# Own rows of the input loaded first, over two queues, and used alone by the first matmuls

**Profile.** One profiled execution on the slowest core, in us unless ns is written; L12 is line 12 of the kernel. 1 busy time (PEld: TensorE's weight loads), 2 busy tenths in 40 slices (PEclk: granted clock), 3 DMA queues, 4 the chain that ended last, 5 costly groups with the idle time before them and its releaser, 6 DMA issues.

```text
span 298.5 us, 5470 instructions; the slowest of 8 cores (295.7 to 298.5 us)
## 1 busy us (share of the span) xinstructions
PE 289.3 (97%) x1832; PEld 263.2 (88%) x1832; DVE 217.3 (73%) x477; ACT 185.6 (62%) x383; POOL 165.2 (55%) x180
## 2 busy tenths in 40 slices
PE   7797999999999999999999999999999999999995
PEld 7696999888998989898989898989898989898994
DVE  1965453768788779778978787868786868586784
ACT  2465543656685857575757585758475857676751
POOL 1057452675786868457754866395729471747010
PEclk9999799999999999999999999999999999999999
DMA  7997100073655365436452735273625361516101
GB/s 225 282 235 182 48 0 0 14 198 92 146 161 136 95 153 128 122 88 160 112 136 70 176 96 153 51 170 99 159 57 142 69 162 39 133 34 166 35 3 70
DMA packets 27643, 34.32 MB, mean 115 GB/s; under 512 B 8672, under 2 KB 24416, under 8 KB 27232
## 3 DMA queue, kind: packets, MB, share of 16 engines
q1 hardware_dynamic: 25376, 26.63, 32.9%
q0 software_dynamic: 2240, 7.34, 10.8%
HBM read 12.72 MB, written 0.52 MB: 44 GB/s over the span
## 4 chain that ended last, share of the span: by engine, by line
PE 92%; DVE 3%; DMA 2%; issue 1%; POOL 0%; ACT 0%; DVEq 0%
PE ps L461 89%; PE ps L593 2%; DMA xin_or_acc_y<-x 2%; DVE stats L729 1%; PE ps L559 1%; DVE xin_or_acc_y L750 1%; POOL up_or_pT L399 0%; DVE moments L735 0%; ACT up_or_pT L614 0%; DVE xT_lo L765 0%; DVE w_lo L761 0%; DVE xin_or_acc_y L861 0%; DVEq L152 0%; DVE rstd L321 0%; PE ps L563 0%
## 5 line engine op out<-in xcount | busy, mean ns | idle before, releaser
L399 POOL TENSOR_TENSOR up_or_pT<-xq_eg_or_moved,up_or_pT 128x512 fp32r<-128x512 f32 (+2 forms) x42 | 41.8, 1019 | 35.1 <-ACT up_or_pT L614 35.0
L690 ACT ACTIVATE prob_or_up_raw<-ps,neg_max 128x256 f32<-128x256 f32 (+1 forms) x64 | 50.7, 792 | 16.7 <-DVE neg_max L818 16.7
L818 DVE CUSTOM_DVE_ANT_0 ps<-ps,mask 128x256 f32<-128x256 f32 (+1 forms) x64 | 52.4, 835 | 5.3 <-PE ps L461 4.2
L399 POOL TENSOR_TENSOR w_lo<-w_raw,w_hi 128x512 fp32r<-128x512 f32 x31 | 40.1, 1295 | 28.0 <-ACT w_hi L614 27.9
L399 POOL TENSOR_TENSOR up_or_pT<-down_or_moved,up_or_pT 128x512 fp32r<-128x512 f32 (+2 forms) x42 | 42.1, 1016 | 17.5 <-ACT up_or_pT L614 17.4
L614 ACT ACTIVATE qk_hi<-ps 128x512 fp32r<-128x512 f32 x48 | 28.6, 598 | 26.3 <-PE ps L461 25.1
L773 DVE TENSOR_TENSOR qk_lo<-ps,qk_hi 128x512 fp32r<-128x512 f32 x32 | 22.1, 690 | 27.4 <-ACT qk_hi L614 27.4
L461 PE MATMUL ps<-xT_hi,w_hi 128*128 128x512 f32 x96 | 38.0, 396 | 0.0
L461 PE MATMUL ps<-xT_hi,w_lo 128*128 128x512 f32 x96 | 37.8, 394 | 0.0
L461 PE MATMUL ps<-xT_lo,w_hi 128*128 128x512 f32 x96 | 37.7, 393 | 0.0
L461 PE MATMUL ps<-w_lo,xT_hi 128*128 128x256 f32 x128 | 37.5, 293 | 0.1
(11 more groups left out here) (113 smaller groups left out, 652.9 us busy)
## 6 DMA issues: line engine op xcount, KB each, us to landing
xq_eg_or_moved<-blocks_or_down_raw SPq DMA_DIRECT2D x128, 80.0 KB, 2.5
down_or_moved<-blocks_or_relu SPq DMA_DIRECT2D x112, 80.0 KB, 2.1
w_raw<-w POOLq DMA_DIRECT2D x28, 256.0 KB, 3.8
xin_or_acc_y<-x SPq DMA_DIRECT2D x1, 1024.0 KB, 5.4
w_raw<-w SPq DMA_DIRECT2D x4, 256.0 KB, 9.0
prob_or_up_raw<-up_w SPq DMA_DIRECT2D x1, 1024.0 KB, 10.2
blocks_or_down_raw<-down_w SPq DMA_DIRECT2D x1, 1024.0 KB, 14.3
xq_eg_or_moved<-xT_hi SPq DMA_DIRECT2D x2, 256.0 KB, 7.3
```

What stands on the lines that cost most here:

```text
L399: return pool.tensor_tensor(dst, raw, high.bitcast(F32), ALU.subtract)
L690: act.activation(prob_at(i), sc_cols(i), ACT.Exp, bias=neg_max[:, at:at + 1], scale=-1.0, accum_out=prob_sum[:, at:at + 1]).then_inc(s_exp, 1)
L818: dve.tensor_tensor_reduce(out=sc_cols(i), in0=sc_cols(i), in1=mask[:, S - 2 * P * (i + 1):S], scale=1.0, scalar=MASKED, op0=ALU.add, op1= ...
```

**Old kernel.**

| | before |
|---|---|
| time, median of 3 executions | 299.5 us (299.32 to 300.36) |
| the profiled execution: time / span of its slowest core | 300.77 us / 298.5 us |
| spans of the 8 cores | 295.7 to 298.5 us |
| mean granted TensorE clock of the 8 cores (full = 1) | 0.991 to 1.000 |
| PE busy | 289.3 us (97%) |
| DVE / ACT / POOL busy | 217.3 / 185.6 / 165.2 us |
| share of PE in the chain that ended last | 92% |

**Reference program.**

```python
x = L0_attn_hidden_states                       # (4, 1024, 256)
xn = _layernorm(x)
# attention
q, k, v = heads(xn @ Wq), heads(xn @ Wk), heads(xn @ Wv)   # 16 heads of 128
probs = softmax(where(causal, q @ k.T * 128 ** -0.5, -inf))
attn = merge(probs @ v) @ Wo
# feed-forward
top2 = top_k(xn @ gate_w, 2)[0].sum(-1, keepdims=True)
y = square(relu(xn @ up_w)) @ down_w + (xn @ expert_weight) * top2
ffn = layernorm(y) * ln_gamma + ln_beta
return x + attn + ffn
```

**Change tried.** The program's input `x_own` (the core's 512 own rows, which lay in DRAM before too) is loaded first, in two halves by partitions, one issued by SP and one by ScalarE, straight into the accumulator `acc`; the other 512 rows follow likewise into two of the four raw weight buffers. The first eight loads are issued four by SP and four by ScalarE, where all were issued by SP. `norm` becomes two steps of four tiles each, with a chain of small VectorE operations of its own. Transposes 0 and 1 are of own rows and write `xq_hi`/`xq_lo`; transposes 2 and 3 are of the other rows and write the odd blocks of xT. The four transfers between xq and xT now run the other way: they bring the own columns into xT, and the first V and K wait for them. Experts and up wait for own transposes alone and come first in the prologue; Q of head 0 reads xq. The loads of the second Q/K weights, of Wo and of down_w are issued later, after the last transpose. The 20 transposes that kept TensorE running after the moments are gone. The rest of the prologue is put in a new order; PERIOD and EPILOGUE stay.

```diff
-WARM_AGAIN = 20
 PROLOGUE = [
-    ("norm", 0, 0, None), ("scale", 0, 3, "dve"), ("scale", 0, 4, "dve"), ("scale", 0, 2, "dve"), ("scale", 0, 1, "dve"),
-    ("split", 2, 0, "dve"), ("scale", 0, 5, "dve"), ("split", 0, 0, "pool"), ("scale", 0, 7, "dve"), ("scale", 0, 0, "act"),
-    ("scale", 0, 6, "act"), ("xturn", 0, 0, 6), ("xturn", 0, 1, 5), ("split", 5, 0, "pool"), ("split", 5, 1, "pool"), ("xturn", 0, 2, 1),
-    ("xturn", 0, 3, 7), ("v", 0, 0, 4), ("qk", 0, 0, 5), ("qk", 0, 1, 3), ("up", 0, 0, 1), ("split", 5, 2, "dve"), ("split", 4, 0, "dve"),
+    ("split", 4, 0, "pool"), ("norm", 0, 0, None), ("scale", 0, 0, "dve"), ("scale", 0, 1, "dve"), ("scale", 0, 2, "dve"),
+    ("split", 5, 0, "dve"), ("scale", 0, 3, "act"), ("xturn", 0, 0, 6), ("xturn", 0, 1, 4), ("split", 5, 1, "pool"), ("norm", 0, 1, None),
+    ("expert", 0, 0, 7), ("split", 0, 0, "pool"), ("split", 5, 2, "pool"), ("split", 5, 3, "pool"), ("expert", 0, 1, 5), ("up", 0, 0, 4),
+    ("up", 0, 1, 6), ("expert", 0, 2, 1), ("scale", 0, 6, "act"), ("hid", 0, 0, None), ("scale", 0, 7, "act"), ("scale", 0, 4, "act"),
+    ("expert", 0, 3, 3), ("hid", 0, 1, None), ("scale", 0, 5, "dve"), ("up", 0, 2, 5), ("up", 0, 3, 7), ("xturn", 0, 2, 3),
+    ("xturn", 0, 3, 1), ("split", 2, 0, "pool"), ("qk", 0, 2, 4), ("qk", 0, 0, 5), ("qk", 0, 1, 6), ("v", 0, 0, 1), ("hid", 0, 2, None),
...
+        raw = [w_raw[:, a, :] for a in (0, 2, 1, 3)]
+        others = w_raw[:, 2:4, :].rearrange("p a (b d) -> p (a b) d", b=2)
...
+        def x_out(i, parts):
+            if i < 2:
+                return parts[0][:, :, i * 2 * P:(i + 1) * 2 * P].rearrange("p k (u j) -> p k u j", j=BLOCK)
+            cols = slice((i - 2) * 4 * P, (i - 1) * 4 * P)
+            return parts[1][:, :, cols].rearrange("p k (u o j) -> p k u o j", o=2, j=BLOCK)[:, :, :, 1, :]
...
 sync
-            sp.dma_start(xin[:, :, :], x).then_inc(s_x, 16)
-            sp.dma_start(w_raw[:, PART_V, :], w[0, PART_V]).then_inc(s_first[PART_V], 16)
-            sp.dma_start(w_raw[:, 0, :], w[0, 0]).then_inc(s_first[0], 16)
+            sp.dma_start(acc[0:BLOCK], x_own[0:BLOCK]).then_inc(s_own, 16)
             sp.dma_start(prob[:, 0:KT * INTER], up_w).then_inc(s_upraw, 16)
-            sp.dma_start(eg_raw, eg_w).then_inc(s_eg, 16)
-            sp.dma_start(w_raw[:, 1, :], w[0, 1]).then_inc(s_first[1], 16)
+            sp.dma_start(others[0:BLOCK], rest_of_x(0)).then_inc(s_others, 16)
+            sp.dma_start(raw[0], w[0, 0]).then_inc(s_first[0], 16)
+            sp.wait_ge(s_xtlo, 2)
+            for dst, src in ((xT_hi, xq_hi), (xT_lo, xq_lo)):
+                for k in range(KT):
+                    own = dst[:, k, :].rearrange("p (u o j) -> p u o j", o=2, j=BLOCK)[:, :, 0, :]
+                    sp.dma_start(own.bitcast(F32), src[:, k, :].rearrange("p (u j) -> p u j", j=BLOCK).bitcast(F32)).then_inc(s_xq, 16)
+            sp.wait_ge(s_xt, 4)
+            sp.dma_start(raw[1], w[0, 1]).then_inc(s_first[1], 16)
             sp.dma_start(down_raw, down_w).then_inc(s_downraw, 16)
...
-            for dst, src in ((xq_hi, xT_hi), (xq_lo, xT_lo)):
-                sp.wait_ge(s_xtlo, QT)
...
-            sp.wait_ge(s_xt, QT)
-            sp.dma_start(acc, x_own).then_inc(s_acc_x, 16)
...
 scalar
+            act.dma_start(acc[BLOCK:P], x_own[BLOCK:P]).then_inc(s_own, 16)
+            act.dma_start(eg_raw, eg_w).then_inc(s_eg, 16)
+            act.dma_start(others[BLOCK:P], rest_of_x(1)).then_inc(s_others, 16)
+            act.dma_start(raw[PART_V], w[0, PART_V]).then_inc(s_first[PART_V], 16)
...
 tensor
             for _ in range(WARM_UP):
-                pe.transpose(bank(0, 0, P), ident[:, :], ident[:, :])
-            pe.wait_ge(s_moments, 1)
-            for _ in range(WARM_AGAIN):
                 pe.transpose(bank(0, 0, P), ident[:, :], ident[:, :])
 qk
-                    if n == 0:
-                        pe.wait_ge(s_xtlo, QT if i else QT // 2)
+                    if n == 0 and i < 2:
+                        pe.wait_ge(s_xq, 16 * 2 * KT)
+                        pe.wait_ge(s_xtlo, 3 + i)
+                    elif n == 0:
+                        pe.wait_ge(s_xtlo, 2)
 v
                     if n == 0:
-                        pe.wait_ge(s_xtlo, i + 1)
+                        pe.wait_ge(s_xq, 16 * 2 * KT)
+                        pe.wait_ge(s_xtlo, 3 + i // 2)
 expert
-                    pe.wait_ge(s_xq, 16 * 2 * KT)
+                    pe.wait_ge(s_xtlo, i // 2 + 1)
 up
-                    pe.wait_ge(s_xtlo, 2 * n + 2)
+                    pe.wait_ge(s_xtlo, n + 1)
 vector, norm
-                    dve.wait_ge(s_x, 16)
-                    for t in range(NT):
-                        statistics(xin[:, t, :], t)
-                    take_moments(0, NT)
-                    dve.wait_ge(s_moments, 1)
-                    deviations(dve, link, slice(0, NT)).then_inc(s_rstd, 1)
+                    dve.wait_ge((s_own, s_others)[i], 2 * 16)
+                    for t in range(i * QT, i * QT + QT):
+                        statistics(x_tile(t), t)
+                    take_moments(i * QT, i * QT + QT)
+                    dve.wait_ge(s_moments, i + 1)
+                    deviations_by_dve(dve, link, i)
```

More of the change, by code:

```diff
@@ L36 @@
 LAST_BANK = 0
+SMALL_BANK = 2
 TAIL = NT - 2
@@ new lines @@
+    ("xturn", 0, 3, 1), ("split", 2, 0, "pool"), ("qk", 0, 2, 4), ("qk", 0, 0, 5), ("qk", 0, 1, 6), ("v", 0, 0, 1), ("hid", 0, 2, None),
+    ("hid", 0, 3, None), ("up", 1, 0, 7), ("up", 1, 1, 3), ("scores", 0, 0, None), ("scores", 0, 1, None), ("split", 6, 0, "pool"),
+    ("v", 0, 1, 7), ("v", 0, 2, 4), ("exp", 0, 0, None), ("exp", 0, 1, None), ("v", 0, 3, 6), ("scores", 0, 2, None),
+    ("scores", 0, 3, None), ("flip", 0, 0, None), ("flip", 0, 1, None), ("exp", 0, 2, None), ("split", 1, 0, "pool"), ("exp", 0, 3, None),
@@ new lines @@
+    ("flip", 0, 2, None), ("down", 0, 0, 6), ("down", 0, 1, 7), ("weights", 1, 0, None), ("hid", 1, 0, None), ("hid", 1, 1, None),
+    ("flip", 0, 3, None), ("up", 1, 2, 1), ("up", 1, 3, 6), ("hid", 1, 2, None), ("hid", 1, 3, None), ("qk", 1, 0, 7), ("qk", 1, 1, 5),
+    ("qk", 1, 2, 6), ("down", 1, 2, 7), ("scores", 1, 0, None), ("scores", 1, 1, None), ("beta", 0, 0, None), ("exp", 1, 0, None),
+    ("exp", 1, 1, None), ("flip", 1, 0, None), ("qk", 2, 0, 6), ("part", 0, 0, None), ("weights", 1, 1, None), ("scores", 1, 2, None),
@@ new lines @@
+    ("scores", 1, 3, None), ("exp", 1, 2, None), ("exp", 1, 3, None), ("qk", 2, 1, 6), ("qk", 2, 2, 4), ("flip", 1, 1, None),
+    ("flip", 1, 2, None), ("part", 0, 1, None), ("down", 1, 3, 1), ("scores", 2, 0, None), ("scores", 2, 1, None), ("part", 0, 2, None),
+    ("part", 0, 3, None), ("part", 0, 4, None), ("flip", 1, 3, None), ("flip", 2, 0, None), ("exp", 2, 0, None), ("pv", 0, 0, None),
+    ("exp", 2, 1, None), ("qk", 3, 0, 4), ("flip", 2, 1, None), ("pv", 0, 1, None), ("weights", 2, 0, None), ("pv", 0, 2, None),
@@ L85 @@
+    ("qk", 3, 1, 3), ("qk", 3, 2, 5), ("scores", 2, 2, None), ("scores", 2, 3, None), ("part", 0, 5, None), ("weights", 1, 2, None),
+    ("exp", 2, 2, None), ("exp", 2, 3, None), ("flip", 2, 2, None), ("flip", 2, 3, None), ("pv", 0, 3, None), ("fin", 0, 0, None),
 ]
@@ L220, in layer_kernel @@
         s_uplo_pool = sem("up_split_by_pool")
-        s_xn, s_xn_act, s_xt, s_xthi, s_xtlo, s_xq = (sem(n) for n in ("xn_made", "xn_made_by_act", "x_turned", "xT_hi_made", "xT_lo_made", "xq_moved"))
+        s_xn, s_xn_act, s_xt, s_xthi, s_xtlo, s_xq = (sem(n) for n in ("xn_made", "xn_made_by_act", "x_turned", "xT_hi_made", "xT_lo_made", "own_moved"))
         s_ex, s_exread = sem("expert_done"), sem("expert_read")
@@ L293, in lo_count, with x_tile, rest_of_x, xn_tile @@
             return sum(lo_by_pool(h, k) == lo_by_pool(n, kt) for h in range(n + 1) for k in range(TAIL) if (h, k) <= (n, kt))
+        def x_tile(t):
+            return acc[:, t, :] if t < QT else others[:, t - QT, :]
+        def rest_of_x(a):
+            return x[BLOCK:P].rearrange("p (t a) d -> p a t d", a=2)[:, a]
+        def xn_tile(t):
+            return y[:, t, :] if t < QT else others[:, t - QT, :]
         def made_by(kind, n, i):
@@ L335, in deviations, with deviations_by_dve @@
             return times_sum(r, t, 1.5 ** 2, r)
+        def deviations_by_dve(dve, link, half):
+            ts = slice(half * QT, half * QT + QT)
+            h, t, s, u, again, made = (bank(SMALL_BANK, (6 * half + n) * NT, QT) for n in range(6))
+            g, s2, r = guess[:, ts], tmp[:, ts], tmp2[:, ts]
+            dve.tensor_scalar(h, moments[:, ts, 1], EPS, -0.5, ALU.add, ALU.mult)
+            link(dve.tensor_scalar(shifted[:, ts], moments[:, ts, 1], EPS, None, ALU.add))
+            link(dve.tensor_scalar(g.bitcast(I32), shifted[:, ts].bitcast(I32), -0.5, RSQRT_GUESS, ALU.mult, ALU.add))
+            link(dve.tensor_tensor(t, h, g, ALU.mult))
+            dve.tensor_tensor(s, t, g, ALU.mult)
+            link(dve.tensor_tensor(s2, t, g, ALU.mult))
```

(40 more changed lines are left out.)

33 lines of the change are left out of this document (13 added, 20 removed).

**Forecast.** TensorE was taken to bound the kernel from its first real matmul on (busy 97% of the span). Sum: 3.8 (start) + 2.15 (hole) + 0.3 (clock) - 1.75 (new holes) = 4.5 us, giving 295.0 us, between 292 and 299.

**After the run.** The kernel now needs 2.1% more time.

| | before | after |
|---|---|---|
| time, median of 4 executions each | 299.41 us | 305.37 us (305.14 to 306.77) |
| ratio after / before, 95% interval | | 1.0207 [1.0187, 1.0227] |
| profiled execution: time / span of the slowest core | 300.77 / 298.5 us | 305.51 / 303.6 us |
| spans of the 8 cores | 295.7 to 298.5 us | 299.9 to 303.6 us |
| mean granted TensorE clock of the cores | 0.991 to 1.000 | 0.980 to 0.988 |

The kernel became 2% slower. TensorE has 20 matmuls fewer (the transposes that went, 2.4 us) and is busy as long as before, since more of them ran at a lower clock, and its idle time grew. Core 3 is the slowest in both profiles, so its rows can be set side by side.

The account below looks back on a forecast made before the run.

Parts of the forecast that it names:

- the periods do not change and pass the gain on to the end: After the prologue: the periods stay as they are, so the gain made earlier reaches the end of the kernel.
- 1.5 to 2 us on new holes: Early experts, ups, first K and V: waits for weights, splits, copies and second norm give back 1.5 to 2 us.
- a disordered prologue might carry into the first heads: First 30 us: TensorE starves 5 us or more, its clock falls, disorder reaches the first heads; about 302 us.
- The start, forecast 3.8 us earlier: Start up to 14.97 us: the first real matmul comes some 3.8 us earlier.
- The halved statistics and moments: Start: half of each needed before the first transposes, 1.36 us less for statistics and 0.33 us for moments.
- the 1.3 us estimated: Start, transfer of x: 1.3 us less, not half of 5.37 us, since up_w and expert weights compete.
- the shorter chain of small VectorE operations: Start: with no weight split between the first scalings, the shorter chain gives about 0.8 us.
- named both loads as a risk: Start: up_w and expert weights compete on the second queue; early experts and ups wait for eg and up_w.
- The hole of 2.15 us before the experts: At 26.53 us, before the 24 expert matmuls: the wait for the copy of own columns goes, 2.15 us.
- 5.95 us: Start and hole before the experts together: forecast gains of 3.8 and 2.15 us.
- credited the clock with 0.3 us of gain: The 5 us behind the old hole: clock fall to 0.67 cost this core 1.6 us; 0.3 us credited.
- the worst case: Strongest way to the other side: TensorE starves in the first 30 us, its clock falls; about 302 us.

**Why the prediction was wrong.**

The forecast was 295.0 us, faster by 4.5 us; measured were 305.4 us, slower by 6.0 us.

**Main cause of the outcome.** The new prologue list puts head 1's last flip (a VectorE transpose of its probabilities) behind score steps of head 2. It also puts a step that waits for head 0's transfers ahead of head 1's last exponentials on ScalarE. Head 1's 16 block transfers, issued one by one over 11 us, therefore began at 71.5 to 74.0 us instead of 67.4 to 70.5 us, and TensorE ran dry before that head's product with V: on the slowest core for 3.96 us, and 1.7 us more for the lower clock behind it (0.83 and 0.66 of full). With these two steps put back in order and nothing else changed, the kernel took 300.2 us instead of 305.4 us; with the flip alone put back, 301.4 us, so the flip is most of it, and what the other step adds is not clear of the noise. Much the same two displacements put into the kernel before took it from 299.2 to 313.4 us.

**The step that failed: "the periods do not change and pass the gain on to the end".** The claim is true of the periods: from head 1 to the last head both kernels keep the same distance, 4.6 us. But I went from the start straight to the periods and took the reordered middle of the prologue as neutral. The list is the program order of every engine, so a reorder at 60 to 75 us is a change of dependencies like any other. I put 1.5 to 2 us on new holes and looked for them in the first 30 us, where TensorE, once started, was not idle on the slowest core; the one that decided lay at 86 us, behind a chain of transfers that takes some 15 us from the last flip to the landing. My warning that a disordered prologue might carry into the first heads hung on TensorE starving in the first 30 us and ended at 302 us; the disorder came without the starving, and cost more.

**The start, forecast 3.8 us earlier.** Over the eight cores the median of the first real matmul moved from 15.7 to 14.3 us, 1.4 us. The halved statistics and moments came as forecast (1.41 and 0.38 us, from 2.72 and 0.65). The transfer gave about 1.1 us (median start of the statistics 6.9 to 5.8 us), near the 1.3 us estimated, though up_w is issued by SP and doesn't share the second queue with the expert weights, as I wrote. For the shorter chain of small VectorE operations, with the missing weight split, I had 0.8 us; the chain itself gave nothing, 2.12 us from the end of the moments to the first scaling against 2.15 us before.

What ate the rest is ScalarE's order: it splits the expert weights and the first piece of up_w before it scales the fourth own tile. So that tile waited for two loads that it doesn't need, on the slowest core from 9.4 to 12.1 us. The 1 MB of up_w landed 8.4 to 10.6 us after its issue on all cores; the expert weights took 9.1 to 10.8 us on four cores and only 4.8 to 6.8 us on the other four, where the tile was scaled no sooner. I had named both loads as a risk but summed as if the own rows alone set the start. Taking the own tiles first gave nothing (305.0 us), because the splits of the own tiles then stood ahead of that of the expert weights, and TensorE waited 2.8 us for it. Holding the other loads back in that same order gave nothing either (305.9 us); the expert weights landed 4.8 to 6.1 us after issue, as they did with all loads issued at once and the two steps put back (4.9 to 6.4 us). A kernel that splits the expert weights first, then takes the own tiles, and up_w only behind them, was not run.

For the loads the Trainium skill, in "Trainium Kernel Development and Optimization", section Key Constraints, says that DMAs issued from SP, ACT and POOL all run on the same 16 DMA engines and interleave, and "DMA: Bandwidth & Descriptors", section Rules for kernel authors, advises against splitting a transfer into two halves of the partitions, as they serialize. By these, two queues would save issue time alone. The trace agrees as far as it goes: half of the bytes in two halves landed 1.1 us sooner, not after half the time, and on the slowest core one half took 3.4 us and the other 4.6 us. The own rows in one transfer were not run.

**The hole of 2.15 us before the experts.** It went, as forecast, but it was sized on one core. In the kernel before, that wait was 2.1, 0.7, 0, 2.2, 0.6, 0.4, 0 and 1.4 us on cores 0 to 7: the cores that started last had least of it. Start and hole together ended at about 17.0 us in the median of the cores, and 14.3 us after the change: 2.7 us, not 5.95 us.

**The clock, not in the sum as a cost.** The change took away the 20 transposes that bridged the wait before, and left TensorE idle for 3.9 of the 5.7 us from 8.7 to 14.4 us on the slowest core. From 12 to 20 us it then ran at 0.64 and 0.53 of the full clock, close to the lower of its two levels (1.2 GHz), which costs 2.8 us there. Over the cores the lower clock (busy time times what the granted clock lacks to 1) costs 1.3 to 3.2 us, 2.6 us in the median; the kernel before lost nothing by it on six cores and 1.6 and 1.7 us on two. That takes back the 2.7 us of start and hole: at head 0's product with V the changed kernel stood at 79.3 us in the median of the cores, the kernel before at 79.1 us. I had credited the clock with 0.3 us of gain and put its fall only into the worst case. With the order mended, filler transposes that closed this gap raised the clock to 1.00 on all cores and the kernel went from 300.2 to 298.4 us, 0.45% below the kernel before. "TensorE: Matmul & The Clock Gate" of the Trainium skill, Part 1, puts it that "the default state is throttled, and activity releases the throttle"; by that rule the filler had to bring the clock back, and the trace agrees, 1.00 from 12 to 20 us with the filler against 0.50 to 0.87 without it.

So the idea of the change, once freed of the two misplaced steps and with TensorE kept running, is worth about 1.2 us of the 4.5 us forecast. Filler added to the kernel before, which lost clock on two cores, was not run.

**What to carry to other kernels.**

Where one list gives the program order of all engines, check a new order step by step for each in-order engine: what does it stand at, and what that others need lies behind it. A step that waits for a transfer belongs behind everything on its engine that feeds the next transfer, above all where a chain of many small transfers (here 16, 11 us to issue) must finish before the next product. When real work moves earlier, keep TensorE running up to it, and size a hole on all cores, since the slowest core's hole may be one that the others don't have.

**What the hardware showed beyond that.**

- The loss from a hole grew out of proportion. Waits of 0.4 to 2.0 us at 84 to 90 us left the clock at 1.00 on all eight cores from 84 to 96 us; in the changed kernel, with waits of 3.1 to 4.3 us there, cores 1, 2, 3, 4 and 6 fell to 0.72 to 0.83 between 90 and 96 us, while cores 0 and 7, with 3.0 and 2.9 us, stayed at 1.00. The length of the wait alone does not decide: in the kernel before, a wait of 2.2 us before the experts was followed by 0.67 on core 3, one of 2.1 us by 1.00 on core 0.
- The last small transfer of head 1's series landed in 4.55, 3.62 or 3.12 us on core 3 of three kernels that issue it at 83.46, 80.16 and 81.68 us. Between the first and the third the series moved forward by 1.4 us, and ScalarE's wait for it fell from 5.4 to 2.2 us. What held the transfer up is not isolated.
- The own rows landed at about the same time with 1.8 MB under way in all as with 2.8 MB (5.9 and 5.8 us in the median). The expert weights, 264 KB issued at the same point of the same queue, took 4.8 to 6.8 us on four cores and 9.1 to 10.8 us on the other four of one execution, and 4.9 to 6.4 us on all eight in another kernel with the same loads. What tells the two apart stays open.
